# One program instead of setup and pairs, other tiles for three small matrix steps, and a new order of the steps

### Which function is being tuned?

```python
xn = _layernorm(x)
q, k, v, z = split(xn @ w_qkvz.T)              # per head 64 each
q, k, v = causal_depthwise_conv4(q, k, v)      # four taps along the tokens
g = -exp(A_log) * softplus(a + dt_bias)        # a, b = xn @ w_ba.T
beta = sigmoid(b)
q = l2norm(q) * DK ** -0.5;  k = l2norm(k)
for t in tokens:                               # per batch row and head
    S = S * exp(g_t)
    delta = (v_t - k_t @ S) * beta_t
    S = S + outer(k_t, delta)
    o_t = q_t @ S
o = o * rsqrt(mean(o * o) + EPS) * norm_weight * sigmoid(z)
y = x + o @ w_out.T
h = fwht(xn * SU_ug) / 64
h = silu(h @ W_gate.T * ws_gate) * (h @ W_up.T * ws_up)
y = y + (fwht(h * SU_dp) / 64) @ W_down.T * ws_dp
```

### What does the change do?

- `setup` and `pairs` become one program, `layer`; each engine runs its part of the setup and then goes on with its string. The loads of the first weights and of all convolution taps are issued in the setup.
- x is loaded in two halves; the squares are taken by ScalarE with an accumulating output, and the normalised x is written by eight instructions of VectorE. The series for the softplus has one instruction for each term where it had two, and beta is computed behind it.
- The fold of W_down moves from VectorE to GpSimd, behind the first pair's `kd.1`.
- Each turn of k is four transposes of 128x128 where it was 16 products with an identity of 64x64; ScalarE copies the result out in four parts, and squares the copy.
- The sums of squares of q alternate between the two column groups of the array, and ScalarE writes them out.
- The second Horner product (`hz.2`) is a 32x32 tile of the corner, and the third writes 32 columns where it wrote 16.
- Several small loads per pair (taps, beta, coefficients, folded W_down) are left out, as the tiles stay whole in SBUF.
- The strings of all engines are new.

```diff
         def tmp(name, shape):
             return sb(name, shape, ctx)
 
...
-        cw = tmp("cw", [2, 3, 4])
-        sc = tmp("sc", [2, UNITS])
+        cw = tmp("cw", [PAIRS, 3, 4])
...
         nwh = tmp("nwh", [1])
         wguT = tmp("wguT", [2, KC, P])
-        fc = tmp("fc", [2])
         th = tmp("th", [B * P])
         hf = tmp("hf", [2, B, P])
...
+        su, sd_, wsu, wsg = (vec[:, a:a + n] for a, n in ((0, KC), (KC, IT), (KC + IT, IT), (KC + 2 * IT, IT)))
+        wdT = xs
...
+        H2 = C // 2
+        top, low = [slice(h * C, h * C + H2) for h in range(2)], [slice(h * C + H2, h * C + C) for h in range(2)]
...
+                    nc.vector.tensor_tensor(stat[:, 3], stat[:, 1], beta[:, m], ALU.mult).then_inc(st_step, 1)
...
+                count = [0]
+
+                def step(ins):
+
+                    count[0] += 1
+                    ins.then_inc(v_step, 1)
+                    dve.wait_ge(v_step, count[0])
+
+                for i in range(2):
+                    ts = slice(4 * i, 4 * i + 4)
+                    dve.wait_ge((x0_in, x1_in)[i], 16)
+                    step(nc.vector.tensor_reduce(st[:, 0, ts], xs[:, ts], AX.X, ALU.add))
+                    step(nc.vector.tensor_scalar(st[:, 1, ts], st[:, 0, ts], -1.0 / HID, None, ALU.mult))
+                    dve.sem_inc(mean_done, 1)
+                dve.wait_ge(sq_done, TT)
+                step(nc.vector.tensor_scalar(st[:, 0, :], st[:, 2, :], 1.0 / HID, LN_EPS, ALU.mult, ALU.add))
+                steps["var"] = count[0]
+                dve.wait_ge(rstd_done, 1)
+                steps["xn"] = count[0]
+                for t in range(TT):
+                    nc.vector.tensor_scalar(xs[:, t, :], xs[:, t, :], st[:, 1, t:t + 1], st[:, 3, t:t + 1], ALU.add, ALU.mult).then_inc(v_step, 1)
+                count[0] += TT
+                dve.wait_ge(const_in, 16)
+                for q in (1, 3):
+                    dve.wait_ge(xnT_ready, q + 1)
+                    nc.vector.tensor_copy(xnT[:, 1, q // 2 * 512:q // 2 * 512 + 512], bank[q][:]).then_inc(xnT_used, 1)
...
+                dve.wait_ge(a_step, 1)
+                step(nc.vector.tensor_scalar(ah[:, 2, :], ah[:, 0, :], -1.0, None, ALU.mult))
+
+                dve.wait_ge(a_step, 3)
+                step(nc.vector.tensor_scalar(ga[:, 0, :, :], ga[:, 5, :, :], 2.0, None, ALU.add))
+                step(nc.vector.reciprocal(ga[:, 6, :, :], ga[:, 0, :, :]))
+                step(nc.vector.tensor_tensor(ga[:, 0, :, :], ga[:, 5, :, :], ga[:, 6, :, :], ALU.mult))
+                step(nc.vector.tensor_tensor(ga[:, 1, :, :], ga[:, 0, :, :], ga[:, 0, :, :], ALU.mult))
+                step(nc.vector.tensor_scalar(ga[:, 6, :, :], ga[:, 1, :, :], 1.0 / 17, None, ALU.mult))
+                for n in (15, 13, 11, 9, 7, 5, 3, 1):
+                    step(nc.vector.scalar_tensor_tensor(out=ga[:, 6, :, :], in0=ga[:, 6, :, :], scalar=1.0 / n, in1=ga[:, 1 if n > 1 else 0, :, :],
+                                                        op0=ALU.add, op1=ALU.mult))
+                step(nc.vector.scalar_tensor_tensor(out=ga[:, 6, :, :], in0=ga[:, 6, :, :], scalar=2.0, in1=ga[:, 2, :, :],
+                                                    op0=ALU.mult, op1=ALU.add))
+                step(nc.vector.tensor_tensor(ga[:, 7, :, :], ga[:, 6, :, :], gb2(ah[:, 2, :]), ALU.mult))
+                steps["g"] = count[0]
+
+                step(nc.vector.tensor_scalar(ga[:, 0, :, :], ga[:, 4, :, :], 1.0, None, ALU.add))
+                step(nc.vector.reciprocal(beta[:], ga[:, 0, :, :]))
+
+                dve.wait_ge(rows_ready, 1)
+                step(nc.vector.tensor_copy(er[:], bank[5][:, 0:256].rearrange("p (a h i) -> p a h i", a=2, h=2)))
+                dve.wait_ge(e0_zero, 1)
+                step(nc.vector.tensor_copy(e0[:, :, :, 0], er[:, :, :, 0]))
+                step(nc.vector.memset(er[:, :, :, 0], 0.0))
+                flat = lambda a: a.rearrange("p a h i -> p (a h i)")
+                step(nc.vector.tensor_tensor_scan(flat(eg[:]), flat(er[:]), flat(e0[:]), 0.0, ALU.mult, ALU.add))
+                dve.sem_inc(rows_made, 1)
...
+                program({"proj": proj, "ff": ff, "e": e, "stats": stats, "gram": gram, "vtr": vtr, "inv": inv, "hz": hz, "ks": ks,
+                         "state": state, "norm": norm, "gated": gated, "turn": turn, "out": out}, """K.out.0 K.turn.1 K.out.1 M.e M.stats K.out.2 K.out.3 M.gram.0 L.hz.0.0 L.hz.0.1 M.gram.1 M.vtr.0 L.hz.1.0 L.hz.1.1
+                         M.gram.2 L.hz.2.0 L.hz.2.1 M.ff M.gram.3 L.hz.3.0 L.hz.3.1 A.proj.0 L.state.0 M.vtr.1 L.ks.1 A.proj.1 M.inv.0 L.state.1
+                         A.proj.2 L.ks.2 M.inv.1 L.norm.0 L.state.2 A.proj.3 L.ks.3 L.gated.0 M.inv.2 L.turn.0 L.norm.1 A.proj.4 L.gated.1
+                         A.proj.5""")
+                dve.wait_ge(acc_done, PAIRS * 4)
...
-                def load(m, q):
-
+                def load(m, q, first=False):
+
+                    if m < 2 and not first:
+                        return
                     wait(sp, w_in, m * 16)
...
-                    wait(sp, cw_in, m * 16)
-                    wait(sp, conv_step, (m - 1) * 18)
-                    sp.dma_start(cw[:, q], conv[m]).then_inc(cw_in, 16)
-                    wait(sp, sc_in, m * 16)
-                    wait(sp, st_step, (m - 1) * 5)
-                    sp.dma_start(sc[:, q], beta[:, m]).then_inc(sc_in, 16)
...
                     wait(sp, kqg_done, m * 2)
+                    if m == 0:
+                        sp.wait_ge(rows_made, 1)
+                        for r, src in enumerate((er, eg)):
+                            for h in range(2):
+                                sp.dma_start(drows[r, h].rearrange("(a p i) -> p a i", a=2, p=P), src[:, :, h, :]).then_inc(rows_out, 16)
+                        sp.wait_ge(rows_out, 16 * 4)
...
+
+                def oload(m, q, first=False):
+
+                    if m < 1 and not first:
+                        return
...
+                xt = x.rearrange("(t p) d -> p t d", p=P)
+                for i in range(2):
+                    sp.dma_start(xs[:, 4 * i:4 * i + 4], xt[:, 4 * i:4 * i + 4]).then_inc((x0_in, x1_in)[i], 16)
+                at = CONST["eyes"][0]
+                sp.dma_start(cst[:, 0:at], consts[:, 0:at]).then_inc(const_in, 16)
+                sp.dma_start(wbas[:], wba).then_inc(gate_in, 16)
+                for h in range(2):
+                    for m, src in enumerate((alog, dtb)):
+                        sp.dma_start(ah[hs[h], m, :], src[h:h + 1, :].broadcast_to([C, PAIRS])).then_inc(gate_in, 16)
+                for v, src in ((su, su_ug), (sd_, su_dp), (wsu, ws_up), (wsg, ws_gate)):
+                    sp.dma_start(v, src).then_inc(ffn_in, 16)
+                sp.dma_start(cw[:], conv.rearrange("m p k t -> p m k t")).then_inc(cw_in, 16)
                 for h in range(2):
                     sp.dma_start(nwh[hs[h], :], nw).then_inc(nw_in, 16)
-                program({"load": load, "rload": rload, "fload": fload, "wload": wload, "oload": oload, "bout": bout, "bin": bin_, "uout": uout, "uin": uin}, """K.oload M.load K.uin L.wload L.bout M.fload L.bin M.rload L.uout""")
+                load(0, 0, True)
+                sp.dma_start(cst[:, at:NCONST], consts[:, at:NCONST]).then_inc(eyes_in, 16)
+                sp.dma_start(wsd[:], ws_dp.broadcast_to([P, HID])).then_inc(wsd_in, 16)
+                sp.wait_ge(xnT_ready, 4)
+                sp.dma_start(wdT[:], wdown).then_inc(wdn_in, 16)
+                load(1, 1, True)
+                oload(0, 0, True)
+                fload(0, 0, True)
+                sp.dma_start(yacc[:], xt).then_inc(res_in, 16)
+                program({"load": load, "rload": rload, "fload": fload, "oload": oload, "bout": bout, "bin": bin_, "uout": uout, "uin": uin}, """M.rload M.fload L.bout L.bin A.load L.uout L.uin L.oload""")
...
                 def proj(m, q, i):
 
+                    if m == 0 and i == 2:
+                        pe.wait_ge(a_step, 4)
+                        for a in range(2):
+                            last = nc.tensor.transpose(bank[5][:, a * P:a * P + P], ga[:, 5, 8 * a:8 * a + 8, :].rearrange("p h u -> p (h u)"), k("ident"))
+                        last.then_inc(rows_ready, 1)
...
+                def turned_blocks(which, H, done):
+
+                    for i in range(4):
+                        last = nc.tensor.transpose(TR[:, i * P:i * P + P], kq[:, which, 2 * H + i // 2, i % 2 * P:i % 2 * P + P], k("ident"))
+                    last.then_inc(done, 1)
+
                 def ktr(m, q, H):
 
                     pe.wait_ge(conv_step, m * 18 + 3 * (H + 1))
                     if H == 0:
-                        wait(pe, qs_done, m * 2)
...
                     else:
-                        pe.wait_ge(kc_done, m * 4 + 2)
-                    turned(0, H, ktr_done)
...
@@ -547,7 +633,7 @@
                     pe.wait_ge(sqq_done, m + 1)
                     pe.wait_ge(nv_done, m * 2 + 2)
```

(165 more changed lines are left out.)

529 lines of the change are left out of this document (180 added, 349 removed).

### Where does the old version spend its time?

One profiled execution on the slowest core, in us unless ns is written; L12 is line 12 of the kernel. 1 busy time (PEld: TensorE's weight loads), 2 busy tenths in 40 slices (PEclk: granted clock), 3 DMA queues, 4 the chain that ended last, 5 costly groups with the idle time before them and its releaser, 6 DMA issues.

```text
span 970.6 us, 32338 instructions
## 1 busy us (share of the span) xinstructions
PE 883.1 (91%) x14250; PEld 652.2 (67%) x14250; DVE 707.4 (73%) x1288; ACT 209.5 (22%) x384; POOL 264.3 (27%) x186
## 2 busy tenths in 40 slices
PE   1638879999999999999999999999999999999685
PEld 1314457776877677777777777767776777768574
DVE  5756767868687868778786968786886878695522
ACT  1202212222131313122221312131222222131100
POOL 0014221504233331415141323323151504233110
PEclk9869889999999999999999999999999999999877
DMA  5040223222221312222222213122222222211101
GB/s 174 6 109 1 55 51 69 57 56 51 55 61 23 84 19 62 58 55 52 67 57 56 50 32 82 25 63 38 64 57 56 52 68 56 57 26 17 28 3 44
DMA packets 133851, 50.87 MB, mean 52 GB/s; under 512 B 114768, under 2 KB 125264, under 8 KB 133584
## 3 DMA queue, kind: packets, MB, share of 16 engines
q1 hardware_dynamic: 133712, 48.81, 22.4%
HBM read 39.98 MB, written 7.60 MB: 49 GB/s over the span
## 4 chain that ended last, share of the span: by engine, by line
PE 77%; DVE 10%; issue 2%; SPq 2%; DMA 1%; POOL 1%; ACT 1%; POOLq 0%; DVEq 0%; ACTq 0%
PE bank L505 23%; PE bank L578 9%; PE bank L524 6%; PE bank L515 5%; PE bank L559 5%; PE bank L657 4%; PE bank L576 3%; PE bank L602 3%; PE bank L550 3%; DVE kq L794 3%; PE bank L613 3%; PE bank L629 3%; PE bank L588 3%; PE bank L659 3%; PE bank L640 2%
## 5 line engine op out<-in xcount | busy, mean ns | idle before, releaser
L505 PE MATMUL bank<-xnT,wq 128*128 128x512 f32 x512 | 266.5, 646 | 30.3 <-DMA wq<-wqkvz_dram 16.8
L794 DVE SCALAR_TENSOR_TENSOR kq<-bank,cw,kq 128x510 f32<-128x510 f32 (+2 forms) x288 | 214.6, 745 | 58.7 <-ACT kq L681 51.3
L505 PEld LDWEIGHTS bank<-xnT,wq 128*128 128x128 f32 x512 | 90.8, 195 | 110.4 <-issue 67.3
L681 ACT ACTIVATE kq<-bank,cw 128x512 f32<-128x512 f32 x96 | 65.9, 686 | 205.6 <-PE bank L505 205.6
L779 POOL TENSOR_TENSOR ost<-ost,cst 128x8 f32<-128x8 f32 x32 | 52.3, 1634 | 202.7 <-DVE ost L932 202.7
L775 POOL TENSOR_TENSOR Sd<-St,dec 128x256 f32<-128x256 f32 x32 | 19.9, 620 | 300.2 <-DVE St L920 195.7
L769 POOL TENSOR_TENSOR kqg<-kq,rows 128x1024 f32<-128x1024 f32 x32 | 75.6, 2382 | 34.4 <-DVE kq L794 34.4
L524 PEld LDWEIGHTS bank<-cst,kq 64*64 64x64 f32 x2048 | 65.5, 136 | 17.6 <-DVE kq L794 13.8
L657 PE MATMUL bank<-wo,oT 128*128 128x256 f32 x256 | 70.2, 387 | 2.9 <-DVE yacc L951 1.5
L524 PE MATMUL bank<-cst,kq 64*64 64x64 f32 x2048 | 71.9, 220 | 0.1
L559 PE MATMUL bank<-kq 64*64 64x128 f32 x1024 | 67.7, 271 | 3.1 <-DVE ATP L839 3.1
(11 more groups left out here) (130 smaller groups left out, 1346.0 us busy)
## 6 DMA issues: line engine op xcount, KB each, us to landing
rows<-decay_rows SPq DMA_DIRECT2D x64, 256.0 KB, 4.5
wq<-wqkvz_dram SPq DMA_DIRECT2D x16, 512.0 KB, 4.0
inverse_blocks<-UU SPq DMA_DIRECT2D x16, 256.0 KB, 2.1
wguT<-wgu_dram SPq DMA_DIRECT2D x8, 256.0 KB, 2.8
base_blocks<-ATP SPq DMA_DIRECT2D x128, 16.0 KB, 1.7
NT<-base_blocks SPq DMA_DIRECT2D x16, 128.0 KB, 2.1
woraw<-wout_dram SPq DMA_DIRECT2D x16, 128.0 KB, 2.3
U<-inverse_blocks SPq DMA_DIRECT2D x128, 16.0 KB, 1.9
```

Source lines behind the costliest of these rows:

```text
L505: last = nc.tensor.matmul(ring[i % 2][:], wq[:, q, kc, i // 2, :], xnT[:, kc, (i % 2) * 512:(i % 2) * 512 + 512], start=kc == 0, stop=kc = ...
L681: nc.scalar.activation(kq[:, i // 2, 2 * (i % 2):2 * (i % 2) + 2, :], split(ring[i % 2][:], 2), ACT.Copy, scale=cw[:, q, i // 2, 3:4]).the ...
L794: nc.vector.scalar_tensor_tensor(out=y[:, :, t:S], in0=p[:, :, 0:S - t], scalar=cw[:, q, i // 2, 3 - t:4 - t], in1=y[:, :, t:S], op0=ALU.m ...
```

### What were the times without the change?

| | before |
|---|---|
| median of 3 runs | 976.74 us (972.14 to 977.84) |
| the profiled execution | 972.64 us, span 970.6 us |
| granted TensorE clock, mean | 0.951 of full speed |
| busy TensorE / VectorE / GpSimd / ScalarE | 883.1 / 707.4 / 264.3 / 209.5 us |
| 180 to 880 us: TensorE, VectorE busy | 696.07 and 547.38 of 700 us |
| Horner products of 48, 32 and 16 columns (L578), 1024 of each, busy | 33.8, 32.1, 31.9 us |
| GpSimd, one kqg product of 128x1024 (L769) | 2382 ns |
| VectorE, one pass over x (L163, L165, L166, L167); reciprocal of 128x256 (L204) | 2.3 us; 1753 ns |
| first and last projection (L505) starts | 61.8 us, 870.3 us |
| first Horner product of pair 0 and of pair 14 (L576) | 137.24 us, 877.76 us |

### What was expected?

The prediction took TensorE to bound the middle and VectorE's setup the part ahead of it. From 976.7 us it took 26 for TensorE's rounds and 22 for the start, giving 929 us, 910 to 950 in 8 cases of 10.

### What happened to the run time?

The kernel now needs 5.4% less time.

| | before | after |
|---|---|---|
| median, each of 4 runs | 975.82 us (972.14 to 977.84) | 922.87 us (921.86 to 924.66) |
| ratio | | 0.9463, 95% interval 0.943 to 0.9496 |
| span of the profiled execution | 970.6 us | 920.0 us |
| start: up to the first Horner product of pair 0 | 137.2 us | 126.0 us |
| middle: from there to that of pair 14 | 740.5 us | 702.9 us |

The account below looks back on a forecast made before the run.

Parts of the forecast that it names:

- the three forms: Each round on TensorE: sums of squares of q, turning of k and second Horner product together save 1.6 us, 26 us for 16 pairs.
- the sums of q in two column groups: Each round on TensorE: 32 instructions go from 0.063 us each to 0.031, 1.0 us less.
- the turning of k by four 128x128 transposes for each half: Each round on TensorE: a half goes from 1.1 us to 0.9, so both halves give 0.4 us.
- the second Horner product as a 32x32 tile: Each round on TensorE: instructions, not columns, set its cost; the smaller tile gives 0 to 0.5 us, counted as 0.2.
- The start: Setup: first convolution sum follows the decay rows, 20 us earlier, and the rows come some 6 us forward; 22 us counted.
- less 4 for GpSimd: After the setup: GpSimd's fold of W_down, about 22 us, may hold up pair 1 and give some gain back.
- The rows of the decays: VectorE's setup: two passes of 2.3 us and the reciprocal of beta leave its path, bringing the rows some 6 us forward.
- The end: From pair 14's Horner product to the store: 93 us, unchanged.
- The way to be slower: Each of 16 rounds: ScalarE's four k copies and GpSimd's later kd stall TensorE about 4 us, 993 us; slower 0.03.

### Why was the prediction right, and which of its terms were not?

The prediction was 929 us, in a range of 910 to 950; 922.9 us were measured. The direction and the mechanism hold: TensorE, busy all through the middle, has less to do, and VectorE's first convolution sums start 21 us earlier. That the sum comes within 7 us is luck in part. In the profiled executions (970.6 and 920.0 us) the start gave 11.2 us where 22 were counted, and all that follows gave 39.4 where 26 were counted; the two errors, 10.8 and 13.4 us, nearly cancel.

**The main cause.** In the middle of the kernel, from the first Horner product of the first pair of heads to that of the fifteenth (14 rounds of the loop), TensorE is busy in all but 4 to 5 us, and 37.6 of the 50.6 us of span that went are time that TensorE no longer needs there. With the three changed forms of its products put back the kernel took 949.8 us, 27 us more; with the sums of squares of q alone put back, 936.5 us, 14 us more. The prediction had 1.6 us a round for the three forms, 22 us in 14 rounds. The middle, 740.5 us before and 702.9 after, divides so (a fall of the clock, told below, costs 1.6 us by an estimate):
- 15.1 us are the sums of q in two column groups (middle of 718.0 us with them put back). The prediction had 1.0 us a round, 14 in the middle's 14 rounds. The sums themselves give 0.85 a round, 11.9 us; the other 3.2 are two falls of the clock.
- 2.2 us are the turning of k by four 128x128 transposes for each half (705.1 us with it put back). The prediction had 0.4 us a round, 5.6 us in the middle, from 1.1 us for the old form and 0.9 for the new, the latter by the setup's transposes. Both were too high. The old form steps on in 0.93 us, as its products overlap. The new one needs 0.58: the setup's transposes had weight loads of 230 ns, as they are in the loop at a granted clock of 0.50, and in the loop at 1.00 they take 141 ns. But the transposes sit between products on 64x64 tiles, which step on 0.05 to 0.1 us later at each change of tile size, and that ate most of the gain.
- 12.0 us are left for the second Horner product as a 32x32 tile, as 29.3 us go back with all three forms. It was not put back alone, so this is a remainder, and it holds two more falls (four with all three forms put back, two with the sums alone), 3.2 us. That leaves 8.8. The timelines agree: its 64 instructions take 1.13 us from start to start and not 1.84, and with what the neighbours lose 0.59 us a round are left, 8.3 us. **This is the form that was mis-sized most:** the prediction saw that 16, 32 and 48 columns cost the same and took 0.2 us a round from a guess of 0 to 0.5; the busy time fell by 0.8 us a round (32.1 to 19.4 us for 16 pairs), and the step by 0.59.
- 8.3 us come with the new order, the missing loads and the rest (740.5 to 732.2 us with all three forms put back). The prediction had nothing for it. Three more falls went with it (seven before, four with the forms put back), 4.8 us; 3.5 are left for the order and the loads, which were not tried apart.

**The clock.** This is the largest term that the prediction lacked. Behind the 2 us of narrow products for q the granted clock fell from 1.00 to 0.50 (2.4 to 1.2 GHz) in 7 of the middle's 14 rounds before, in 4 of 14 with the three forms put back, in 2 with the sums of q alone, and in none after. (In the kernel with later loads there is one fall in the middle, at 123.2 us, but not behind the sums of q.) Such a fall costs 1.6 us (a round of 53.1 us beside 51.4). Seven make about 11 us, an estimate, so that nearly a third of what the middle gained is clock. Why it fell in some of these rounds and not in others is not settled; that the long run of sums is a condition is shown by the kernel in which only they are put back, since it has two falls there and the kernel after none.

**The start.** The prediction counted 22 us: 20 because the convolution sums no longer wait for the fold of W_down and for the second program, 6 from a shorter setup, less 4 for GpSimd. The first convolution sum did start 21.0 us earlier, at 45.3 us. But the first Horner product started only 11.2 us earlier. Two steps failed:
- The fold was moved to GpSimd, where it runs beside VectorE's inverse of the 16x16 blocks. The prediction saw only that it might hold up GpSimd's own work. It holds up VectorE: four steps of 0.2 to 0.4 us took 1.7 to 6.3 us. The trace before had a sign of it, a product of 0.27 us that took 2.31 beside one of GpSimd's products of 2.4 us. With the fold moved to an earlier place the stretch from first sum to first Horner product was 71.5 us and not 80.7, and the kernel took 913.5 us and not 922.9. The Trainium skill (SBUF — State Buffer, Who interferes with whom) states that a VectorE instruction with two SBUF inputs contends with a GpSimd instruction that reads SBUF, over a pair of ports that only one of them can hold. The trace agrees: all four held steps have two SBUF inputs, and the convolution sums, which read one input from PSUM, stayed at 2.31 us for three.
- The rows of the decays were to be ready 6 us earlier and were 1.4 us earlier. The two passes and the reciprocal did leave VectorE's path. But GpSimd's four memsets, now in the setup, held the first of the eight products that write the normalised x for 4.45 us, so that the eight took 6.7 us; with the memsets moved to where GpSimd idles they took 2.7 us. Another 3 us went in the products for beta and the decays, which took 7.0 us and not 3.9. The clock was still low in this execution, and no run shows that the change caused it: they ran from 22.4 to 29.2 us, and the trace's first row of a granted clock of 1.00 stands at 29.3 us. In the kernel before it stands at 24.6 us and they ran from 24.9 on. In the kernel with all three forms put back it stands at 25.9 us, in their midst, and their weight loads took 227 ns ahead of it and 138 behind it. With the memsets moved and the clock up in time the rows ended at 38.1 us, 8.5 us earlier than before.

**The end.** It was to stay at 93 us and is 91.

**The way to be slower.** ScalarE's longer copies and GpSimd's later work were to stall TensorE by 4 us a round. TensorE's idle time in the middle is 4.6 us in all, and was 3.9. ScalarE's 46 us more of work fit into its idle time. They buy little, though: with the turning of k and ScalarE's single copy put back, the kernel took 918.3 us, not more than the changed one. Its middle is 2.2 us longer; the 3.1 us of quicker products for beta in its start hide that.
